# Attention and feed-forward kernel: unit 2 projected from unsplit weights in two chunks, units and weight splits moved among the first slots, one transpose moved in slot 28

## The chip, the cores and the metric

One core of one Trainium2 chip runs the whole program. The metric is the device time of one execution in microseconds (us), from the launch of the program on the core to its end. The kernel before was timed three times; a profile of one more execution goes with it.

The engines carry the names of the profile: PE is TensorE (matmuls), DVE is VectorE, ACT is ScalarE, POOL is GpSimd, and SP (SyncE) issues the DMA transfers. All five run at once, each works off its own list in order, and they wait for one another by semaphores.

## What is computed

The input is one sequence `x` of 1024 rows of 256. Cut to what matters, in float32:

```python
q, k, v = x @ Wq.T, x @ Wk.T, x @ Wv.T      # 16 heads of q, 4 of k and v, 128 wide
q = q * cos + rotate_half(q) * sin          # the same for k
qf, kf = elu(q) + 1, elu(k) + 1
for s in range(1024):                       # linear attention, causal
    state += kf[s][:, None] * v[s][None, :]
    z += kf[s]
    out[s] = (qf[s] @ state) / (qf[s] @ z + 1e-6)
x = layernorm(x + out @ Wo.T)
x = layernorm(x + (silu(x @ w1q.T) * (x @ w3q.T)) @ w2q.T)   # weights rounded to -s, 0, s
```

## The kernel before

**Split numbers.** Most products are made of two parts: each operand is stored as a high half (`_hi`, a rounded copy that ScalarE makes) and a low half (`_lo`, what is left, a subtraction of VectorE or GpSimd), and TensorE adds three products, low by high, high by high, high by low. A few early products are made from the unsplit float32 numbers instead ("raw").

**Tiles.** The 1024 rows are 4 pairs of two chunks of 128. The weights of k and q come in pieces K, Q0, Q1, Q2 and Q3 (each 256 x 512), V is that of v, and 6 to 9 are the four pieces of `Wo`. A unit is one piece times one pair: unit 0 is k of pair 0, units 1 to 4 are the four groups of q (four heads each) of pair 0, unit 5 is k of pair 1, and so on. Every unit passes through this chain:

- `project(u)` on TensorE into two banks of PSUM, 24 matmuls, or `project_raw(u)`, unsplit, chunk by chunk, 16 matmuls for each chunk;
- `swap_halves(u)` on ScalarE: PSUM to `by_sin`, the halves of the head swapped (two operations, called swap(u) below);
- `times_sin(u)` on GpSimd, `by_sin` times the table;
- `times_cos(u)` on VectorE, from PSUM to `by_cos`, which also sets the bank free for the next unit: `project(u)` of units above 3 waits for `times_cos(u-1)`;
- `rotated(u)` on VectorE, `by_cos` plus `by_sin` (rotation(u) below), `exps(u)` on ScalarE, and `feature(u)` on VectorE, into `qf` or `kft`.

The units 0 and 1 go through the same chain in chunks (the functions `first_...`), with the products held in PSUM.

**Slots.** The main loop has 32 slots, 8 for each pair: slot n is pair n // 8, group (n % 8) // 2, chunk n % 2. In a slot TensorE makes `scores(n)` (key by query, from `q_hi`, `q_lo`, `kt_hi`, `kt_lo`), then the `items(n)` of that slot (projections of later units, v, transposes of k, in pair 3 the feed-forward part), `out_project(n-2)`, `turn_attn(n-1)` (transposes of the attention's output) and `attend(n)`: masked scores by v, queries by the state, and one matmul that makes the update of the state from the transposed k. `attend(n)` needs `mask(n)` of VectorE, which needs `scores(n)`. VectorE does in slot n `split_attn(n-2)` (at_lo(n-2)), `normalise(n-1)`, `mask(n)`, and then its part for the units and splits. ScalarE does at_hi(n-2), the exponentials, q_high(n+1) and the swaps, the copies of v and k and the high halves of weights. GpSimd does q_low(n+1), the products with sine and the low halves of most weights. The order in each engine's list is written out by hand, in four functions `slot(n)` and the lists ahead of and behind the loop. Where a slot is named below (L numbers are those of the code before), the code is at L573 to L665 for TensorE, L832 to L918 for ScalarE, L1189 to L1320 for VectorE and L1407 to L1466 for GpSimd.

**Transfers.** SP loads x, K, the tables, Q0, Q1, V, Q2, the constants, Q3, 6, x of pair 1 and its tables. `SLOT` says where a piece lies: pieces 7, 8 and 9 go where Q1, Q2 and Q3 lie, so each waits until that piece is split. `HIGH`, `BY_POOL` and `BY_DVE` give the order in which the halves of the pieces are made, for the counts in `wait_split`.

**Slot 28.** In it TensorE transposes the rows of pair 2 after the first layernorm (`turn_x1`) into the bank `at_ps`, which `turn_attn(27)` writes next; that waits until ScalarE and VectorE have read the bank (x1t_hi, x1t_lo), and `attend(28)` stands behind it.

## Time and profile before

| what | us |
|---|---|
| median of 3 runs | 280.99 (280.97 to 283.45) |
| the profiled execution, its time | 280.64 |
| the profiled execution, its span (first to last instruction) | 278.8 |
| busy: PE, DVE, ACT, POOL | 260.6, 223.8, 152.2, 146.1 |
| mean granted clock of TensorE | 0.995 of full speed |

The span is the part that the trace sees; 1.84 us of the profiled execution's own time lie around it. Busy times are sums over instructions. A row of the timeline gives the start in us from the span's start, the length, the engine, the line, what is written and read, the shape, and, in brackets, how long the engine sat idle before it and whose work ended the idle time. A row for PE with x24 would be 24 records; a float32 product that isn't split makes several records. Matmul rows overlap a little, since their ends are modelled.

### The profile page before, as it was taken

How to read it: one execution, taken by the hardware profiler on the slowest of the kernel's cores; microseconds unless marked ns; L12 is line 12 of the kernel's file. 1: busy time of each engine (PE TensorE's matmuls, PEld its weight loads, DVE VectorE, ACT ScalarE, POOL GpSimd, SP SyncE). 2: the span in 40 equal slices, each digit the busy share in tenths (PEclk: the TensorE clock that was granted, in tenths of full speed). 3: DMA queues.
4: the chain of work that ended last, by engine and by line, in shares of the span. 5: the costliest groups of instructions: out<-in, count | busy, mean ns of one | idle time of the engine just before them, and what ended most of it. 6: DMA issues, size and time to landing. Idle time of an engine off the chain costs nothing.

```text
span 278.8 us, 5366 instructions
## 1 busy us (share of the span) xinstructions
PE 260.6 (93%) x2040; PEld 247.7 (89%) x2040; DVE 223.8 (80%) x405; ACT 152.2 (55%) x227; POOL 146.1 (52%) x99
## 2 busy tenths in 40 slices
PE   8988798989999999999999999999999899998990
PEld 8957587978999999999999999999999799997980
DVE  2877979699995879978959699899798678547893
ACT  4687864956473765574734554827334544432652
POOL 0798775994853525519425445395444334223561
PEclk9999999999999999999999999999999999999997
DMA  7962430107200010000000000000000000100012
GB/s 230 339 203 78 133 133 1 41 0 254 86 0 2 0 40 1 2 0 2 1 0 2 1 2 0 4 0 2 0 2 0 0 2 0 41 0 2 1 38 75
DMA packets 9032, 11.99 MB, mean 43 GB/s; under 512 B 518, under 2 KB 6448, under 8 KB 9008
## 3 DMA queue, kind: packets, MB, share of 16 engines
q1 hardware_dynamic: 9008, 11.67, 12.9%
q8 instruction: 16, 0.26, 0.4%
q14 instruction: 8, 0.07, 0.1%
HBM read 10.61 MB, written 1.05 MB: 42 GB/s over the span
## 4 chain that ended last, share of the span: by engine, by line
PE 66%; DVE 8%; POOL 4%; ACT 3%; issue 2%; POOLq 0%; DVEq 0%; ACTq 0%
PE ps L530 14%; PE ps L405 12%; PE ps L496 8%; PE ps L498 8%; PE ps L477 6%; PE ps L566 5%; PE ps L515 4%; PE ps L435 2%; PE ps L584 2%; PE ps L502 2%; POOL by_sin L1379 2%; DVE qf L980 1%; ACT x_all L828 1%; DVE kft L980 1%; POOL q_lo L1384 1%
## 5 line engine op out<-in xcount | busy, mean ns | idle before, releaser
L1384 POOL TENSOR_TENSOR q_lo<-qf,q_hi 128x512 fp32r<-128x512 f32 x31 | 46.9, 1511 | 37.0 <-ACT q_hi L692 37.0
L1379 POOL TENSOR_TENSOR by_sin<-by_sin,cos_sin 128x1024 f32<-128x1024 f32 x18 | 46.0, 2556 | 34.2 <-ACT by_sin L692 34.2
L692 ACT ACTIVATE by_sin<-ps 64x1024 f32<-64x1024 f32 (+1 forms) x40 | 39.1, 978 | 28.2 <-PE ps L405 27.8
L405 PE MATMUL ps<-xc_lo,w_hi 128*128 128x256 f32 x144 | 41.0, 285 | 3.9 <-DVE by_cos L962 1.5
L498 PE MATMUL ps<-state,qf 128*128 128x129 f32 x224 | 43.3, 275 | 0.0
L405 PE MATMUL ps<-xc_hi,w_hi 128*128 128x256 f32 x144 | 40.6, 282 | 0.0
L405 PE MATMUL ps<-xc_hi,w_lo 128*128 128x256 f32 x144 | 40.6, 282 | 0.0
L1405 POOL TENSOR_TENSOR w_hi<-by_cos,w_hi 114x256 fp32r<-114x256 f32 (+1 forms) x24 | 17.4, 738 | 38.8 <-ACT w_hi L692 38.5
L530 PE MATMUL ps<-wo_hi,at_lo 128*128 128x256 f32 x124 | 35.3, 285 | 0.4 <-DVE at_lo L1069 0.4
L962 DVE TENSOR_TENSOR by_cos<-ps,cos_sin 128x1024 f32<-128x1024 f32 x18 | 22.0, 1221 | 16.8 <-ACT by_sin L692 16.7
L530 PE MATMUL ps<-wo_lo,at_hi 128*128 128x256 f32 x124 | 34.8, 281 | 0.0
L530 PE MATMUL ps<-wo_hi,at_hi 128*128 128x256 f32 x124 | 34.7, 280 | 0.0
L498 PEld LDWEIGHTS ps<-state,qf 128*128 128x128 f32 x224 | 34.0, 192 | 0.0
L405 PEld LDWEIGHTS ps<-xc_lo,w_hi 128*128 128x128 f32 x144 | 27.4, 190 | 6.9 <-issue 5.9
L969 DVE SCALAR_TENSOR_TENSOR by_cos<-by_cos,by_sin 128x1024 f32<-128x1024 f32 x18 | 29.2, 1622 | 0.1
L405 PEld LDWEIGHTS ps<-xc_hi,w_hi 128*128 128x128 f32 x144 | 27.4, 191 | 0.9
L405 PEld LDWEIGHTS ps<-xc_hi,w_lo 128*128 128x128 f32 x144 | 27.5, 191 | 0.0
L692 ACT ACTIVATE at_hi<-ps 128x512 fp32r<-128x512 f32 x31 | 18.3, 592 | 15.9 <-PE ps L515 15.8
L1069 DVE TENSOR_TENSOR at_lo<-ps,at_hi 128x512 fp32r<-128x512 f32 x31 | 21.1, 682 | 7.2 <-ACT at_hi L692 7.2
L748 ACT ACTIVATE qf<-by_cos,neg_one 128x1024 f32<-128x1024 f32 x15 | 17.3, 1151 | 17.1 <-PE ps L502 11.3
L496 PE MATMUL ps<-raw,probs 128*128 128x129 f32 x128 | 24.8, 275 | 0.0
L530 PEld LDWEIGHTS ps<-wo_hi,at_lo 128*128 128x128 f32 x124 | 23.6, 191 | 1.0 <-DVE at_lo L1069 0.6
(133 smaller groups left out, 689.7 us busy)
## 6 DMA issues: line engine op xcount, KB each, us to landing
raw_ffn<-wo_t SPq DMA_DIRECT2D x4, 512.0 KB, 3.9
raw_ffn<-wq_t SPq DMA_DIRECT2D x3, 512.0 KB, 9.8
raw_ffn<-w_t SPq DMA_DIRECT2D x2, 682.0 KB, 4.8
xt<-x_t SPq DMA_DIRECT2D x4, 256.0 KB, 5.9
cos_sin<-tables SPq DMA_DIRECT2D x4, 256.0 KB, 4.1
x_all<-x_seq SPq DMA_DIRECT2D x1, 1024.0 KB, 6.4
out<-x_all SPq DMA_DIRECT2D x8, 128.0 KB, 1.7
raw_ffn<-w_t SPq DMA_DIRECT2D x1, 570.0 KB
```

The source lines that it names most:

```text
L405: last = nc.tensor.matmul(dst[:, h, :], wp[:, k, h * P:(h + 1) * P], xp[:, k, :], start=(k == 0 and m == 0), stop=(k == KT - 1 and m == 2))
L496: last = nc.tensor.matmul(o, probs[:, h * P:(h + 1) * P], values, start=True, stop=chunk == 0)
L498: last = nc.tensor.matmul(o, qf[(GROUPS * pair + g) % 2][:, h, c * P:(c + 1) * P], state[:, g, 0:VW], start=False, stop=True)
L530: last = nc.tensor.matmul(y_ps[:, c, :], ap[:, h * P:(h + 1) * P], wp[:, hh, :], start=(hh == 0 and m == 0 and c == 0), stop=(hh == HEADS ...
L692: return nc.scalar.activation(out_ap, in_ap, ACT.Copy)
L748: nc.scalar.activation(dst, by_cos[u % 2][:, :, :], ACT.Exp, bias=neg_one[:, :]).then_inc(a_ex, 1)
L962: nc.vector.tensor_tensor(by_cos[u % 2][:, :, :], unit_ps(u), table(pair, 0), ALU.mult).then_inc(v_cos, 1)
L969: nc.vector.scalar_tensor_tensor(by_cos[u % 2][:, :, :].rearrange(flat), by_cos[u % 2][:, :, :].rearrange(flat), 1.0, by_sin[u % 2][:, :, ...
L1069: nc.vector.tensor_tensor(lo, at_ps, hi.bitcast(F32), ALU.subtract).then_inc(v_al, 1)
L1379: nc.gpsimd.tensor_tensor(by_sin[u % 2][:, :, :], by_sin[u % 2][:, :, :], sin, ALU.mult).then_inc(g_sin, 1)
L1384: nc.gpsimd.tensor_tensor(q_lo[n % 2][:, :, :], qf[(GROUPS * pair + g) % 2][:, :, c * P:(c + 1) * P], q_hi[n % 2][:, :, :].bitcast(F32), A ...
L1405: nc.gpsimd.tensor_tensor(g_lo[i % HC][0:n, :], gate[i % 2][0:n, :], g_hi[i % HC][0:n, :].bitcast(F32), ALU.subtract).then_inc(f_gl, 1)
```

## The change

- Unit 2 (group 1 of q, pair 0, piece Q1) is projected with `project_raw(2)` ahead of slot 0, directly behind unit 1, in place of the split `project(2)`, which stood behind the two chunks of v. Its banks are 4 and 5, and its chain runs in chunks (`first_swap`, `first_times_sin`, `first_times_cos`, `first_rotated`, `first_exps`, `first_feature`). Its products lie in SBUF: `by_cos[0]` and `qf[1]`, not PSUM as for units 0 and 1.
- The second chunk of v goes into bank 0; `project(3)` waits until it is copied, and slot 0 doesn't any more.
- `project(3)` moves from slot 0 to slot 1, behind `project_v_raw(2)`, which moves there from slot 2. In slot 2 `out_project(0)` stands ahead of the items.
- Weight splits: the high and low halves of Q1 move from ahead of slot 0 into slot 3, those of Q2 to the end of the start (high) and slot 0 (low), those of Q3 into slot 1. The low half of 7 moves from GpSimd in slot 2 to VectorE in slot 3, that of 8 from slot 3 to slot 4, that of 9 from slot 4 to slot 5. The high halves of V and 9 move one slot later. Q1 takes the place in memory that Q3 had, so the pieces 7, 8, 9 now follow Q2, Q3, Q1.
- VectorE: `first_k_low(1)` moves behind `mask(0)`; `times_cos(3)` moves from slot 1 to slot 2, behind the low half of x; in slot 4 of pair 0 `times_cos(6)` stands ahead of `rotated(5)`.
- Slot 28: `attend(28)` stands ahead of `turn_attn(27)`.

```diff
-            return ps[:, 6 * u + c, :].rearrange("p (r t) -> p r t", r=REP)
+            return ps[:, (0, 6, 4)[u] + c, :].rearrange("p (r t) -> p r t", r=REP)
+
+        def cos_part(u, c):
+            return chunk_ps(u, c) if u < 2 else by_cos[0][:, :, chunk_of(c)]
+
+        def exp_part(u, c):
+            return chunk_ps(u, c) if u < 2 else qf[1][:, :, chunk_of(c)]
...
-        SLOT = {K: 0, Q0: 1, V: 2, Q1: 3, Q2: 4, Q3: 5, 6: 6, 7: 3, 8: 4, 9: 5}
-        HIGH = [K, Q0, Q1, Q2, Q3, 6, 7, 8, V, 9]
-        BY_POOL = [K, Q0, Q1, Q2, Q3, 7, 8, 9]
-        BY_DVE = [6, V]
+        SLOT = {K: 0, Q0: 1, V: 2, Q2: 3, Q3: 4, Q1: 5, 6: 6, 7: 3, 8: 4, 9: 5}
+        HIGH = [K, Q0, Q2, Q3, 6, 7, Q1, 8, V, 9]
+        BY_POOL = [K, Q0, Q2, Q3, Q1, 8, 9]
+        BY_DVE = [6, 7, V]
...
-                if n:
+
+                if n and n != 28:
                     turn_attn(n - 1)
                 attend(n)
+                if n == 28:
+                    turn_attn(n - 1)
...
             project_raw(1)
+            project_raw(2)
             project_v_raw(0)
             project_v_raw(1)
-            project(2, 0)
-            project(2, 1)
...
             first_exps(1, 0)
+            first_swap(2, 0)
+            q_high(0)
+            first_swap(2, 1)
+            first_exps(1, 1)
             copy_v(0)
-            q_high(0)
-            split_weight(Q2)
-            copy_v(1)
-            first_exps(1, 1)
-            swap_halves(2)
             first_k_high(1)
             q_high(1)
+            split_weight(Q2)
             copy_k(0, at_ps)
+            first_exps(2, 0)
+            first_exps(2, 1)
+            copy_v(1)
             copy_k(1, ps[:, 7, :])
-            split_weight(Q3)
-            exps(2)
```

**VectorE in slots 2 and 3.** `at_lo` is split_attn, `den` to `attn` is normalise, `probs` the mask, `xc_lo1` the low half of x of pair 1, L962 and L980 are times_cos. Before, from mask(2) on:

```order
L1047 TENSOR_TENSOR probs<-ps,const 128x512
L969 SCALAR_TENSOR_TENSOR by_cos1<-by_cos1,by_sin1 128x1024
L946 TENSOR_TENSOR xc_lo1<-xt1,xc_hi1 128x512
L962 TENSOR_TENSOR by_cos0<-ps,cos_sin0 128x1024
L1069 TENSOR_TENSOR at_lo<-ps,at_hi 128x512
L1053 TENSOR_SCALAR den<-ps 128x4
L1056 TENSOR_TENSOR state<-ps,state 128x129
L1058 RECIPROCAL rden<-den 128x4
L1063 TENSOR_TENSOR attn<-ps,rden 128x512
L1047 TENSOR_TENSOR probs<-ps,const 128x512
```

Of the change, from mask(2) on:

```order
L1069 TENSOR_TENSOR probs<-ps,const 128x512
L964 TENSOR_TENSOR xc_lo1<-xt1,xc_hi1 128x512
L980 TENSOR_TENSOR by_cos1<-ps,cos_sin0 128x1024
L987 SCALAR_TENSOR_TENSOR by_cos1<-by_cos1,by_sin1 128x1024
L980 TENSOR_TENSOR by_cos0<-ps,cos_sin0 128x1024
L1091 TENSOR_TENSOR at_lo<-ps,at_hi 128x512
L1075 TENSOR_SCALAR den<-ps 128x4
L1078 TENSOR_TENSOR state<-ps,state 128x129
L1080 RECIPROCAL rden<-den 128x4
L1085 TENSOR_TENSOR attn<-ps,rden 128x512
L1069 TENSOR_TENSOR probs<-ps,const 128x512
L998 SCALAR_TENSOR_TENSOR qf0<-qf0,by_cos1 128x1024
```

times_cos of unit 3 (`by_cos1<-ps`) stood in slot 1, ahead of these rows, and now follows the low half of x; the rotation follows it, and only then comes times_cos of unit 4.

**GpSimd from the start into slot 4.** `w_lo` and `wo_lo` are low halves of weights, `q_lo` is q_low, `by_sin` is times_sin. Before, from q_low(1) on:

```order
L1384 TENSOR_TENSOR q_lo1<-qf0,q_hi1 128x512
L1361 TENSOR_TENSOR w_lo<-raw_ffn,w_hi 128x1024
L1384 TENSOR_TENSOR q_lo0<-qf1,q_hi0 128x512
L1379 TENSOR_TENSOR by_sin1<-by_sin1,cos_sin0 128x1024
L1384 TENSOR_TENSOR q_lo1<-qf1,q_hi1 128x512
L1379 TENSOR_TENSOR by_sin0<-by_sin0,cos_sin0 128x1024
L1361 TENSOR_TENSOR wo_lo<-raw_ffn,wo_hi 128x1024
L1384 TENSOR_TENSOR q_lo0<-qf0,q_hi0 128x512
L1379 TENSOR_TENSOR by_sin1<-by_sin1,cos_sin1 128x1024
L1361 TENSOR_TENSOR wo_lo<-raw_ffn,wo_hi 128x1024
L1437 MEMSET raw 128x8x2
```

Of the change, from q_low(1) on:

```order
L1413 TENSOR_TENSOR q_lo1<-qf0,q_hi1 128x512
L1390 TENSOR_TENSOR w_lo<-raw_ffn,w_hi 128x1024
L1413 TENSOR_TENSOR q_lo0<-qf1,q_hi0 128x512
L1390 TENSOR_TENSOR w_lo<-raw_ffn,w_hi 128x1024
L1408 TENSOR_TENSOR by_sin1<-by_sin1,cos_sin0 128x1024
L1413 TENSOR_TENSOR q_lo1<-qf1,q_hi1 128x512
L1408 TENSOR_TENSOR by_sin0<-by_sin0,cos_sin0 128x1024
L1413 TENSOR_TENSOR q_lo0<-qf0,q_hi0 128x512
L1408 TENSOR_TENSOR by_sin1<-by_sin1,cos_sin1 128x1024
L1390 TENSOR_TENSOR w_lo<-raw_ffn,w_hi 128x1024
L1466 MEMSET raw 128x8x2
L1413 TENSOR_TENSOR q_lo1<-qf0,q_hi1 128x512
```

The low half that stood ahead of q_low(1) (Q2) now follows it; in slot 3, behind times_sin of unit 5 (`by_sin1` with `cos_sin1`), stands the low half of Q1 where that of piece 8 stood, and piece 7's is gone from this list.

## Rows read from the trace of the kernel before

**Rows 1.** the page, busy time of the engines, and one of its groups (last: mean ns)
```profile
PE 260.6 (93%) x2040; PEld 247.7 (89%) x2040; DVE 223.8 (80%) x405; ACT 152.2 (55%) x227; POOL 146.1 (52%) x99
...
L962 DVE TENSOR_TENSOR by_cos<-ps,cos_sin 128x1024 f32<-128x1024 f32 x18 | 22.0, 1221 | 16.8 <-ACT by_sin L692 16.7
```

**Rows 2.** busy us in two stretches: length, PE, PEld, DVE, ACT, POOL, PEclk, DMA
```profile
20.00:72.40 52.40, 46.10 (x346) 41.47 (x345) 44.94 (x59) 36.03 (x45) 39.76 (x19) 1.00 0.31 97
72.40:248.00 175.60, 174.06 (x1407) 169.41 (x1408) 143.70 (x263) 89.87 (x135) 84.13 (x56) 1.00 0.02 6
```

**Rows 3.** the chain that ended last: start us, us, what
```profile
57.09 3.34 POOL by_sin L1379
...
66.06 1.14 DVE w_lo L952
...
72.44 1.66 PE ps L405 x12
```

**Rows 4.** timeline of POOL: start us, us, engine, line, operation [idle before]
```profile
25.49 1.72 POOL L1384 TENSOR_TENSOR q_lo<-qf,q_hi 128x512 fp32r<-128x512 f32 x1
...
32.35 1.27 POOL L1384 TENSOR_TENSOR q_lo<-qf,q_hi 128x512 fp32r<-128x512 f32 x1 [1.82 <-ACT q_hi L692]
...
60.36 2.40 POOL L1361 TENSOR_TENSOR wo_lo<-raw_ffn,wo_hi 128x1024 fp32r<-128x1024 f32 x1
62.72 2.26 POOL L1384 TENSOR_TENSOR q_lo<-qf,q_hi 128x512 fp32r<-128x512 f32 x1
```

**Rows 5.** timeline of DVE
```profile
24.20 1.88 DVE L1034 TENSOR_TENSOR kt_lo<-kft,kt_hi 128x512 fp32r<-128x512 f32 x1
26.00 0.68 DVE L1047 TENSOR_TENSOR probs<-ps,const 128x512 f32<-128x512 f32 x1
...
43.68 0.68 DVE L1069 TENSOR_TENSOR at_lo<-ps,at_hi 128x512 fp32r<-128x512 f32 x1
...
45.95 1.22 DVE L980 SCALAR_TENSOR_TENSOR qf<-qf,by_cos 128x1024 f32<-128x1024 f32 x1
...
61.49 2.36 DVE L980 SCALAR_TENSOR_TENSOR kft<-kft,by_cos 128x1024 f32<-128x1024 f32 x1
...
67.12 0.68 DVE L1069 TENSOR_TENSOR at_lo<-ps,at_hi 128x512 fp32r<-128x512 f32 x1
```

**Rows 6.** timeline of PE, start and first slots
```profile
5.48 7.64 PE L381 MATMUL ps<-xt,raw 128*128 128x128 f32 x64
12.96 3.60 PE L417 MATMUL ps<-raw,xt 128*128 128x512 f32 x8
17.84 0.35 PE L405 MATMUL ps<-xc_lo,w_hi 128*128 128x256 f32 x1 [1.28 <-POOL w_lo L1361]
...
22.51 0.36 PE L405 MATMUL ps<-xc_lo,w_hi 128*128 128x256 f32 x1
...
26.74 1.16 PE L496 MATMUL ps<-v,probs 128*128 128x129 f32 x8 [1.12 <-DVE probs L1047]
...
27.88 0.48 PE L477 MATMUL ps<-q_hi,kt_lo 128*128 128x512 f32 x1
...
40.46 0.60 PE L515 MATMUL ps<-const,attn 128*128 128x128 f32 x4
...
67.85 0.38 PE L530 MATMUL ps<-wo_hi,at_lo 128*128 128x256 f32 x1 [0.41 <-DVE at_lo L1069]
```

**Rows 7.** timeline of ACT
```profile
37.56 2.05 ACT L692 ACTIVATE by_sin<-ps 64x1024 f32<-64x1024 f32 x2 [3.34 <-PE ps L405]
...
40.65 1.05 ACT L692 ACTIVATE wo_hi<-raw_ffn 128x1024 fp32r<-128x1024 f32 x1
```

**Rows 8.** timelines of PE, then DVE, slot 28
```profile
223.35 0.63 PE L515 MATMUL ps<-const,attn 128*128 128x128 f32 x4 [1.50 <-DVE x1t_lo L1098]
...
225.75 0.48 PE L477 MATMUL ps<-q_hi,kt_lo 128*128 128x512 f32 x1
...
225.62 0.69 DVE L1069 TENSOR_TENSOR at_lo<-ps,at_hi 128x512 fp32r<-128x512 f32 x1 [0.97 <-ACT at_hi L692]
```

More of the change, by code:

```diff
@@ L174, in build @@
         p_v = sem("v_projected")
-        p_u0 = [sem(f"first_chunk_projected{u}") for u in range(2)]
+        p_u0 = [sem(f"first_chunk_projected{u}") for u in range(3)]
         p_kn = sem("k_natural_ready")
@@ L189, in build @@
         a_ex = sem("exp_ready")
-        a_sh0 = sem("first_q_chunk_swapped")
-        a_ex0 = [sem(f"first_chunk_exp_ready{u}") for u in range(2)]
+        a_sh0 = [sem(f"first_chunk_swapped{u}") for u in range(3)]
+        a_ex0 = [sem(f"first_chunk_exp_ready{u}") for u in range(3)]
         a_kh0 = sem("first_k_chunk_high_split")
@@ L209, in build @@
         v_sin = sem("first_unit_times_sin")
-        v_cos0 = [sem(f"first_chunk_times_cos{u}") for u in range(2)]
-        v_ro0 = [sem(f"first_chunk_rotated{u}") for u in range(2)]
-        v_qf0 = [sem(f"first_chunk_feature_ready{u}") for u in range(2)]
+        v_cos0 = [sem(f"first_chunk_times_cos{u}") for u in range(3)]
+        v_ro0 = [sem(f"first_chunk_rotated{u}") for u in range(3)]
+        v_qf0 = [sem(f"first_chunk_feature_ready{u}") for u in range(3)]
         v_cos = sem("unit_times_cos")
@@ L244, in build @@
         g_sin = sem("unit_times_sin")
-        g_sin0 = sem("first_q_chunk_times_sin")
+        g_sin0 = [sem(f"first_chunk_times_sin{u}") for u in range(3)]
         g_ql = sem("q_low_split")
@@ L373, in project_raw @@
                 if u:
-                    loaded(pe, Q0)
+                    loaded(pe, PIECE_OF_UNIT[u])
                 for c in range(2):
@@ L401, in project @@
                     for k in range(KT):
-                        if u < UNITS + 2 and h == 0 and k == 0:
+                        if u < UNITS + 3 and h == 0 and k == 0:
                             wait_split(pe, piece)
@@ L412, in project_v_raw @@
                 loaded(pe, V)
-                if chunk == 2:
+                if chunk == 1:
+                    pe.wait_ge(v_qf0[0], 1)
+                elif chunk == 2:
                     pe.wait_ge(a_v, 1)
@@ L599, in items @@
                         turn_k(1, ps[:, 7, :])
-                        project(3, 0)
-                        project(3, 1)
-                elif j == 1 and pair:
-                    project(unit(pair, 4), 0)
-                    project(unit(pair, 4), 1)
+                elif j == 1:
+                    if pair == 0:
+                        project_v_raw(2)
+                    u = unit(pair, 4) if pair else 3
+                    project(u, 0)
+                    project(u, 1)
                 elif j == 2 and more:
@@ L634, in slot @@
                 scores(n)
+                if n == 2:
+                    out_project(0)
                 items(n)
-                if n >= 2:
+                if n > 2:
                     out_project(n - 2)
@@ L725, in first_exps @@
                     act.wait_ge(v_ro0[u], 1)
-                nc.scalar.activation(chunk_ps(u, c), by_cos[u][:, :, chunk_of(c)], ACT.Exp,
+                nc.scalar.activation(exp_part(u, c), by_cos[u % 2][:, :, chunk_of(c)], ACT.Exp,
                                      bias=neg_one[:, :]).then_inc(a_ex if c else a_ex0[u], 1)
@@ L751, in q_high @@
                 pair, g, c = pgc(n)
-                if n == 0:
-                    act.wait_ge(v_qf0[1], 1)
+                if n in (0, 2):
+                    act.wait_ge(v_qf0[unit(pair, g + 1)], 1)
                 else:
@@ L849, in slot @@
                     q_high(n + 1)
-                if j == 0:
+                if j == 0 and pair:
                     swap_halves(unit(pair, 3))
@@ L853, in slot @@
                     copy_v(2 * pair + 1)
+                if n == 1:
+                    split_weight(Q3)
+                    split_weight(6)
+                    swap_halves(3)
+                if n == 2:
+                    split_x(1)
                 if (n == 2) if pair == 0 else (j == 1):
@@ L1012, in first_rotated @@
                     dve.wait_ge(v_cos0[u], 1)
-                    dve.wait_ge(g_sin0, u)
+                    if u:
+                        dve.wait_ge(g_sin0[u], 1)
                 cols = chunk_of(c)
-                nc.vector.scalar_tensor_tensor(by_cos[u][:, :, cols], chunk_ps(u, c), 1.0, by_sin[u][:, :, cols],
+                nc.vector.scalar_tensor_tensor(by_cos[u % 2][:, :, cols], cos_part(u, c), 1.0,
+                                               by_sin[u % 2][:, :, cols],
                                                ALU.add, ALU.add).then_inc(v_ro if c else v_ro0[u], 1)
@@ L1210, in slot @@
                     else:
-                        rotated(2)
+                        first_k_low(1)
+                        first_rotated(2, 0)
+                        first_rotated(2, 1)
+                        first_feature(2, 0)
                 if j == 1:
                     if pair == 0:
-                        feature(2)
-                        times_cos(3)
+                        first_feature(2, 1)
                     else:
@@ L1230, in slot @@
                     else:
+                        split_x(1)
+                        times_cos(3)
                         rotated(3)
-                        split_x(1)
                         times_cos(4)
@@ L1246, in slot @@
                     feature(unit(pair, 4))
-                    if more:
+                    if more and pair:
                         rotated(nxt)
@@ L1315, in _ @@
             first_feature(1, 0)
+            first_times_cos(2, 0)
             first_q_low()
             first_rotated(1, 1)
+            first_times_cos(2, 1)
             first_feature(1, 1)
-            times_cos(2)
-            first_k_low(1)
             dve.wait_ge(s_const, 16)
@@ L1448, in _ @@
             split_weight(Q0)
-            first_q_times_sin(0)
-            split_weight(Q1)
-            first_q_times_sin(1)
-            split_weight(Q2)
-            times_sin(2)
+            for u in (1, 2):
+                first_times_sin(u, 0)
+                first_times_sin(u, 1)
             for n in range(SLOTS):
```

69 lines of the change are left out of this document (37 added, 32 removed).

## Prediction

> **What bounds the kernel now.** I read the page first: TensorE is busy for 260.6 of 278.8 us [rows 1]. Then the busy time by stretch [rows 2]: from 72.4 to 248 us TensorE lacks 1.5 us, from 20 to 72.4 us it lacks 6.3 (52.4 less 46.1). So the first slots are where an order can gain or lose, and whatever they gain or lose is carried to the end, since from 72.4 on TensorE follows itself. The chain that ended last says who holds TensorE before 72.4: where I show it, from 57 us to the first projection of slot 7, it runs through GpSimd and VectorE, not through TensorE [rows 3]. The timelines say why. The same VectorE operation (128x1024, both inputs in SBUF) takes 1.22 us at 45.95, where GpSimd is idle, and 2.36 at 61.49, where GpSimd is at work [rows 5]. GpSimd's low split began at 60.36 and ended at about 62.72; VectorE's 2.36 us are the rest of that split and then its own 1.13. GpSimd's next, of 1.27 us when alone (32.35), took 2.26 at 62.72: it waited for VectorE's end at 63.85 [rows 4, 5]. So the two take turns: an operation of GpSimd and one of VectorE with two SBUF inputs never run together, and who asked first is next. An operation of VectorE with an input in PSUM keeps its 0.68 (26.00) while GpSimd works (25.49 to 27.2) [rows 4, 5]. I call this the shared turn. Its prices [rows 4, 5]: 2.36 for a GpSimd operation of 1024 columns (60.36 to 62.72), 1.25 of 512, 1.13 for VectorE's 1024, 0.60 for its 512 (0.68, of which 0.08 overlap the next).
>
> The Trainium skill (SBUF — State Buffer, "Who interferes with whom") says that VectorE with two SBUF inputs and a GpSimd operation that reads SBUF exclude each other for a whole instruction, whatever the size. The row of 24.20 agrees (only 512 columns, 1.88 us) [rows 5]. This speaks against the change: for units 0 and 1 the rotation in chunks reads PSUM and takes no turn, for unit 2 it reads by_cos and by_sin and takes two. If chunks took none, the sum below would be about 1.2 lower.
>
> From 45.95 (feature(3)) to the end of V's low split at 67.12 the turn is all but full: VectorE has seven operations there (3 features, 3 rotations, V), 7.9; GpSimd has q_low x3 (3.75), times_sin x2 and the low splits of 8 and 9 (9.4): 21.1 of 21.2 us. Behind V's split VectorE makes at_lo(4) at 67.12, for which out_project(4) waits until 67.85 [rows 3, 5, 6].
>
> **The change, part by part.** The sum is made against the profiled execution: span 278.8, time 280.64, so 1.84 around it; the median of the runs is 280.99.
>
> Start. The two raw units take 5.48 to 12.96, 3.6 us each after the loads; V's two chunks 3.60 [rows 6]. The third raw unit adds 3.6 and the split projection(2) of 24 matmuls, 2.87, goes: +0.7 of work, but without the wait of 1.28 at 17.84 [rows 6]. Raw work then ends at 16.6, V's at 20.15, and scores(0) begins. On VectorE q_low(0) now meets GpSimd's times_sin of unit 2's first chunk and ends at 19.9, so the second chunk of unit 1 is complete at 22.0; mask(0) follows it at once, at 21.9 instead of 26.00 [rows 5]. attend(0) begins at 22.7 instead of 26.74 [rows 6]. But its last matmul needs the first k copied: at ScalarE copy_v, k_high, q_high, Q2's high split and copy_k stand behind exp(1,1), until 24.4. And scores(1) needs q_low(1), at 24.4 to 25.0: it begins at 25.0, where it began at 27.88 [rows 6] with projection(3), 2.9 us, already done. 25.0 + 2.9 = 27.9: the start gains nothing.
>
> Slots 0 and 1. In the shared turn now stand k_low(1) until 23.1, rotation(2,0), q_low(1), rotation(2,1), then Q2's low split, which stood ahead of slot 0 and now can't begin before its high half is there at 23.9. Its turn comes at 25.55 and ends at 27.9. Projection(3) waits for it: 27.95 to 30.9 (before: 22.51 [rows 6]); v of chunk 2, 1.8 us, is made in the gap. q_low(1) and rotation(2,0) ask within 0.1 us of each other; the other way round copy_v(1) is late instead and projection(3) begins at 29.3. I take the order with the smaller loss; the other adds 0.8 behind slot 3.
> Feature(2,0) waits behind Q2's split until 28.5, so q_high(2), Q3's and 6's high splits at ScalarE end at 31.2. On the turn: q_low(2) to 30.5, feature(2,1) to 31.1, Q3's low split to 33.45, 6's low split to 34.6. In the kernel before, times_cos(3) stood ahead of 6's split; now it stands behind it.
>
> Slot 2. Behind the split: at_lo(0) 34.6, normalise(1) and mask(2), as from at_lo at 43.68 to the feature at 45.95, 2.27 [rows 5]: 36.85. x's low split, 0.7 with its wait for times_sin(3), and times_cos(3), 1.22 [rows 1]: 38.7. Projection(4) waits for that: 38.75 to 41.6. TensorE has by then done all that it had done at 40.46, the transposes of slot 2 [rows 6]: +1.15. It waits for 0.6 in front of attend's last matmul, 1.1 at out_project(0), which now stands ahead and waits for at_lo(0), and 2.0 in front of projection(4).
>
> Slot 3. swap(4) takes 2.05 [rows 7], 41.75 to 43.8; behind it at ScalarE copy_v(2) 0.5, 7's high split 1.0 [rows 7] and at_hi(1) 0.6: at_lo(1) at 45.95 (before 43.68), feature(3) at 48.2 (before 45.95) [rows 5]: +2.25.
>
> From feature(3) to V's low split. Before 21.1 in the turn. Now Q1's split stands where 8's did and 8's where 9's did, at the same price; new are 7's on VectorE, 1.13, and 9's, for which GpSimd asks at 68.2, ahead of V's at 69.3: 2.36. 21.1 + 3.5 = 24.6, and I find no gap in it: 48.2 + 24.6 = 72.8 instead of 67.12: +5.7. at_lo(4) follows and out_project(4) begins at 73.5 instead of 67.85 [rows 6]. The changed order in slot 4 (times_cos(6) ahead of rotation(5)) moves no work.
>
> Slot 6. swap(7) ends at 74.15, behind exp(6), k_high and q_high(7), which wait for the rotation(6) of 69.35; so times_sin(7) (asked at 74.2) now gets its turn before feature(6) (75.1), which ends at 77.75; times_cos(7) 77.7 to 78.9, where the chain has TensorE's projection at 72.44 [rows 3]: +6.5. Slots 7 to 27 aren't edited and TensorE bounds them: 0.
>
> Slot 28. The 1.50 us in which TensorE waited for x1t_lo at 223.35 [rows 8] is now filled by attend(28), about 2 us (223.8 to 225.75 [rows 8]), whose mask is made before x1t_lo. The next wait would be out_project(27)'s for at_lo(27), ready at 226.3 [rows 8], while TensorE asks at about 228: no loss. -1.5.
>
> Not costed: DMA order. Q1 in its new slot is issued as before, V, issued after it, was there at 12.96 [rows 6], so the raw unit doesn't wait; 7, 8 and 9 are loaded after the splits that free their slots, each some 4 us or more before their high split; if one were late by 1 us, ScalarE would pass it on to at_hi.
>
> Sum: 280.64 + 6.5 - 1.5 = 285.6 us.
> Bounds: the other order at the first tie +0.8, and slot 28 giving nothing +1.5: 287.9. Downward, rotation(5) asks 0.3 us after times_sin(6); the other way round 8's split comes later and V's ends at 70.8: -2.0. If 9's also falls behind V's, its 2.36 leaves the chain. Nothing excludes a gain at the start: that bound is the second rival.
>
> **The rivals.**
> 1. The ties fall the other way. For it: margins of 0.1, 0.3 and 1.1 us, in a walk of 50 us. Against: two of them have to turn. 6.5 - 2.0 - 2.36 = 2.1, less 1.5: 281.3 (with one of them 283.2 or 283.6).
> 2. The other side, faster: GpSimd keeps Q2's split off projection(3). For it: mask(0) is 4 us earlier, and the waits of 1.28 at 17.84 and 1.12 at 26.74 go [rows 6]. It decides at Q2's low split: if that has ended by 25.0, projection(3) follows scores(1), swap(3) and times_cos(3) are done 2.9 earlier, before 6's split, and the later turn is reached so early that 3.5 more of it stays under TensorE's work. Then -1.28 - 1.12 + 0.7 = -1.7, less 1.5: 277.4. Against: Q2's high half can't be there before 23.9, and the turn is full later anyway.
> 3. The losses come but slot 28 gives nothing, because at_lo(27), mask(29) or the gates hold TensorE: 287.1. For it: attn(28) still waits for the transposes. Against: over 1.5 us between at_lo(27) and its use.
> TensorE's granted clock is 1.00 from 20 to 248 us [rows 2], with 6.3 us of waits in the first 52; with longer waits a fall from 2.4 towards 1.2 GHz isn't excluded by any row; a stretch of 5 us at half clock, with 4 us of matmuls in it, would cost up to 4. I keep that in the upper end.
> The Trainium skill (TensorE: Matmul & The Clock Gate, "HAM oscillation") warns that a kernel whose TensorE waits often can lose clock; by the rows of this case 12% of waiting did not do it.
>
> **How the numbers follow.** Forecast 0.54, rival 1 0.26, rival 2 0.14, rival 3 0.06. A measurement tells about 1% from no change, that is 278.2 to 283.8. Slower by over 1%: 0.51 of the forecast (its own range is 283.6 to 287.8), 0.08 of rival 1 and rival 3, 0.65. Within 1%: 0.18 of rival 1, 0.03 of the forecast, 0.01 of rival 2, 0.22. Faster: 0.13. The range from 280.6 to 287.8 takes in most of rival 1 and leaves out rival 2 and little above.
>
> **What would show it.** In the profile of the changed kernel: mask(0) near 22, but projection(3) not before 27.5, held by Q2's low split of GpSimd; times_cos(3) ending near 38.7 with TensorE waiting for it; feature(3) near 48; GpSimd and VectorE alternating without a gap until V's low split ends near 73; the first projection of slot 7 near 79; no wait of TensorE between the transposes of x1 and attend(28). The forecast is wrong if V's low split ends before 70, or if projection(3) begins before 26.

## The result and the profile after

The changed kernel takes 288.1 us (median of 4 runs, 287.45 to 289.05), the kernel before 281.01 in the same comparison. The ratio is 1.0244, with a 95% interval of 1.0204 to 1.0283: slower, above the 285.6 forecast and 0.3 above the range. The four executions took 287.45, 287.58, 288.61 and 289.05 us, at mean granted clocks of 0.989, 0.989, 0.978 and 0.982; the second one was profiled.

The page of the changed kernel: span, busy time of the engines, then TensorE's granted clock in 40 slices of the span.

```profile
span 285.6 us, 5392 instructions
...
PE 263.0 (92%) x2048; PEld 250.0 (88%) x2048; DVE 227.6 (80%) x409; ACT 152.4 (53%) x230; POOL 144.1 (50%) x99
...
PEclk9999799999999999999999999999999999999997
```

TensorE is busy 2.4 us longer than before [rows 1], though by the prediction the work grew by 0.7. The fifth slice, from 28.6 to 35.7 us, reads 7: its clock fell there. The windows of TensorE around that place say when (length, busy us, granted clock, DMA share, GB/s):

```profile
27.20:29.10 1.90, 0.02 (x1) 1.00 0.40 98
29.10:31.10 2.00, 2.00 (x13) 0.74 0.48 169
31.10:33.50 2.40, 2.40 (x13) 0.50 0.00 0
33.50:36.00 2.50, 2.50 (x25) 1.00 0.38 83
```

Behind 1.9 us in which TensorE had nothing to do, the clock is at its lower level (1.2 of 2.4 GHz) for about 3.3 us. The timeline of TensorE shows what was hit, and the waits that remain:

```profile
29.08 0.36 PE L412 MATMUL ps<-xc_lo,w_hi 128*128 128x256 f32 x1 [1.93 <-ACT v L703]
...
29.99 0.33 PE L412 MATMUL ps<-xc_hi,w_hi 128*128 128x256 f32 x1
...
30.55 0.41 PE L412 MATMUL ps<-xc_hi,w_hi 128*128 128x256 f32 x1
...
33.51 0.60 PE L522 MATMUL ps<-const,attn 128*128 128x128 f32 x4
...
41.37 0.36 PE L412 MATMUL ps<-xc_lo,w_hi 128*128 128x256 f32 x1 [2.55 <-issue]
...
80.95 0.35 PE L412 MATMUL ps<-xc_lo,w_hi 128*128 128x256 f32 x1 [1.22 <-DVE by_cos L980]
```

Projection(3) begins at 29.08, where it began at 22.51 [rows 6]. Its first matmuls follow one another after 0.12 us, those from 30.3 on after 0.21; it ends at 33.5, 4.4 us behind its start. Projection(4) waits 2.55 us and begins at 41.37 (forecast 38.75), and the first projection of slot 7 at 80.95, where it began at 72.44 [rows 3].

VectorE's timeline, with the rows that answer to [rows 5]:

```profile
21.75 0.68 DVE L1069 TENSOR_TENSOR probs<-ps,const 128x512 f32<-128x512 f32 x1
...
22.94 4.54 DVE L1036 SCALAR_TENSOR_TENSOR by_cos<-by_cos,by_sin 128x512 f32<-128x512 f32 x2
...
31.66 3.26 DVE L970 TENSOR_TENSOR wo_lo<-raw_ffn,wo_hi 128x1024 fp32r<-128x1024 f32 x1 [1.30 <-ACT wo_hi L703]
...
39.94 1.21 DVE L980 TENSOR_TENSOR by_cos<-ps,cos_sin 128x1024 f32<-128x1024 f32 x1
...
50.94 1.22 DVE L998 SCALAR_TENSOR_TENSOR qf<-qf,by_cos 128x1024 f32<-128x1024 f32 x1
...
71.33 3.40 DVE L970 TENSOR_TENSOR w_lo<-raw,w_hi 128x1024 fp32r<-128x1024 f32 x1
74.65 0.68 DVE L1091 TENSOR_TENSOR at_lo<-ps,at_hi 128x512 fp32r<-128x512 f32 x1
```

mask(0) is at 21.75 instead of 26.00. The two rotations of unit 2 (x2) take 4.54 us, and feature(3) comes at 50.94 instead of 45.95. V's low split asks at 71.33 and takes 3.40, so at_lo(4) begins at 74.65 instead of 67.12. GpSimd's timeline shows on whom VectorE waited, the rows that answer to [rows 4]:

```profile
22.84 1.32 POOL L1413 TENSOR_TENSOR q_lo<-qf,q_hi 128x512 fp32r<-128x512 f32 x1 [1.73 <-ACT q_hi L703]
24.12 2.82 POOL L1390 TENSOR_TENSOR w_lo<-raw_ffn,w_hi 128x1024 fp32r<-128x1024 f32 x1
...
31.47 2.36 POOL L1390 TENSOR_TENSOR w_lo<-raw_ffn,w_hi 128x1024 fp32r<-128x1024 f32 x1
...
70.29 3.36 POOL L1390 TENSOR_TENSOR wo_lo<-raw_ffn,wo_hi 128x1024 fp32r<-128x1024 f32 x1
```

q_low(1) has the turn until 24.1, then one rotation, then Q2's low split until 26.9, then the other rotation. Q3's low split (31.47 to 33.83) stands ahead of 6's on VectorE, 9's (70.29 to 73.65, of which the first 1.0 is its own wait) ahead of V's.

Slot 28, TensorE, answers to [rows 8]:

```profile
229.72 0.60 PE L547 MATMUL ps<-const,x_all 128*128 128x128 f32 x4
...
232.16 0.60 PE L522 MATMUL ps<-const,attn 128*128 128x128 f32 x4
232.52 0.48 PE L484 MATMUL ps<-q_hi,kt_lo 128*128 128x512 f32 x1
```

No wait is left there: the transposes of x1 at 229.72, attend(28), the attention's transposes at 232.16, scores(29) at 232.52. From the transposes of x1 to those scores it is 2.80 us; attend(28) itself takes 2.0 of them, and the 1.50 us of [rows 8] are gone.

### The profile page after: what moved, and what is told of

It is laid out like the page before. It is cut to its first block, busy times and chain, and to the rows that moved or that the text cites. A ratio compares the mean times of both kernels' runs of the same rounds, so it can differ in the third digit from the quotient of the medians.

```text
span 285.6 us, 5392 instructions
## 1 busy us (share of the span) xinstructions
PE 263.0 (92%) x2048; PEld 250.0 (88%) x2048; DVE 227.6 (80%) x409; ACT 152.4 (53%) x230; POOL 144.1 (50%) x99
## 4 chain that ended last, share of the span: by engine, by line
PE 74%; DVE 14%; issue 5%; ACT 5%; POOL 1%; POOLq 0%; DVEq 0%; ACTq 0%
PE ps L412 17%; PE ps L537 14%; PE ps L503 8%; PE ps L505 8%; PE ps L484 6%; PE ps L573 5%; PE ps L522 4%; PE ps L444 2%; DVE by_cos L1036 2%; PE ps L591 2%; ACT by_sin L703 2%; PE ps L509 2%; DVE by_cos L987 2%; PE ps L671 2%; DVE w_lo L970 1%
## 5 line engine op out<-in xcount | busy, mean ns | idle before, releaser
L1408 POOL TENSOR_TENSOR by_sin<-by_sin,cos_sin 128x1024 f32<-128x1024 f32 x17 | 41.8, 2460 | 39.4 <-ACT by_sin L703 39.4
L412 PE MATMUL ps<-xc_lo,w_hi 128*128 128x256 f32 x136 | 39.5, 290 | 8.2 <-issue 5.0
L412 PE MATMUL ps<-xc_hi,w_lo 128*128 128x256 f32 x136 | 39.1, 288 | 0.0
L412 PE MATMUL ps<-xc_hi,w_hi 128*128 128x256 f32 x136 | 39.1, 288 | 0.0
L980 DVE TENSOR_TENSOR by_cos<-ps,cos_sin 128x1024 f32<-128x1024 f32 x17 | 20.8, 1221 | 20.0 <-ACT by_sin L703 19.9
L412 PEld LDWEIGHTS ps<-xc_lo,w_hi 128*128 128x128 f32 x136 | 26.6, 195 | 11.5 <-issue 10.6
L1091 DVE TENSOR_TENSOR at_lo<-ps,at_hi 128x512 fp32r<-128x512 f32 x31 | 21.2, 683 | 9.0 <-ACT at_hi L703 9.0
L537 PEld LDWEIGHTS ps<-wo_hi,at_lo 128*128 128x128 f32 x124 | 23.6, 190 | 5.2 <-DVE at_lo L1091 5.0
L412 PEld LDWEIGHTS ps<-xc_hi,w_hi 128*128 128x128 f32 x136 | 26.6, 196 | 0.8
L412 PEld LDWEIGHTS ps<-xc_hi,w_lo 128*128 128x128 f32 x136 | 26.7, 196 | 0.0
L987 DVE SCALAR_TENSOR_TENSOR by_cos<-by_cos,by_sin 128x1024 f32<-128x1024 f32 x17 | 25.6, 1508 | 0.0
L761 ACT ACTIVATE qf<-by_cos,neg_one 128x1024 f32<-128x1024 f32 x14 | 16.1, 1152 | 14.7 <-PE ps L509 11.3
```

Source lines behind the costliest of these rows:

```text
L412: last = nc.tensor.matmul(dst[:, h, :], wp[:, k, h * P:(h + 1) * P], xp[:, k, :], start=(k == 0 and m == 0), stop=(k == KT - 1 and m == 2))
L537: last = nc.tensor.matmul(y_ps[:, c, :], ap[:, h * P:(h + 1) * P], wp[:, hh, :], start=(hh == 0 and m == 0 and c == 0), stop=(hh == HEADS ...
L980: nc.vector.tensor_tensor(by_cos[u % 2][:, :, :], unit_ps(u), table(pair, 0), ALU.mult).then_inc(v_cos, 1)
L987: nc.vector.scalar_tensor_tensor(by_cos[u % 2][:, :, :].rearrange(flat), by_cos[u % 2][:, :, :].rearrange(flat), 1.0, by_sin[u % 2][:, :, ...
L1091: nc.vector.tensor_tensor(lo, at_ps, hi.bitcast(F32), ALU.subtract).then_inc(v_al, 1)
L1408: nc.gpsimd.tensor_tensor(by_sin[u % 2][:, :, :], by_sin[u % 2][:, :, :], sin, ALU.mult).then_inc(g_sin, 1)
```

## The experiments

All are compared with the kernel before, run in the same series. Medians of the kernel before lay between 280.88 and 281.03. By the walk I mean the prediction's list of starts, slot by slot.

Executions begin up to half a us apart: mask(0) is at 21.75 in the profile of the changed kernel, at 22.22 and 21.23 in the next two. So where profiles are compared, the distance from mask(0) to feature(3) says more than the start of feature(3): it is 29.19 us in the changed kernel.

### What lies above the walk: the clock

**Filling one wait.** Between `project_v_raw(2)` and `project(3)` of the changed kernel:

```diff
+                        for _ in range(8):
+                            nc.tensor.matmul(ps[:, 1, 0:P], ones[:, :], ones[:, :], start=True, stop=True)
```

> The changed kernel, with 8 matmuls of ones (nothing reads them) between project_v_raw(2) and project(3), where TensorE waits 1.93 us. Theory (the 1.9 us by which the changed kernel is later than the forecast are mostly TensorE at half clock in project(3), 4.4 instead of 2.9 us, and that fall comes of the wait ahead of it): granted clock 1.00 from 29 to 33.5 us, project(3) in 2.9 us, total 1.2 to 1.6 us less than the changed kernel, 286.5. Rival (the fall has another cause, or the work behind waits for the shared turn anyway): clock still 0.5 to 0.75 there, or clock whole and less than 0.4 us gained.

Measured: 288.07 us (ratio 1.0254, 1.0217 to 1.0291), nothing gained. The reason is in the windows of TensorE:

```profile
36.00:40.70 4.70, 1.65 (x12) 1.00 0.27 93
40.70:45.30 4.60, 4.54 (x25) 0.63 0.00 0
```

Projection(3) now took 2.95 us at the whole clock and began at 29.56. But the wait ahead of projection(4) was 2.96 us, and the clock fell behind that one: projection(4) took 4.45 us, and from mask(0) to feature(3) it was 29.61 us, 0.4 more than without the filling. In this execution the fall stands at the next projection. That fits the theory but doesn't prove that the filled wait kept the fall off projection(3): the version with slot 28 as before (below) had waits of 1.98 and 2.98 us at the same places, unfilled, and no fall in its profile. The one execution here with a granted clock of 0.994 took 286.58 us. The median does not bear out that this one filled wait gives 1.5 us.

**Filling four waits.** The same ahead of projections 3, 4, 5 and 6. From slot 2 on the matmuls add zeros to the output's sums, since every other bank is in use. By the traces one takes 0.24 us (8 of them 1.95), twice what the expectation says:

```diff
+            def cover(count):
+                for _ in range(count):
+                    nc.tensor.matmul(y_ps[:, 0, 0:P], zeros[:, :], ones[:, :], start=False, stop=False,
+                                     skip_group_check=True)
...
                 if n == 2:
                     out_project(0)
+                    cover(9)
+                if n in (3, 4):
+                    cover(4)
```

> The changed kernel with matmuls that change nothing (ones into a bank that the next projection starts anew, or zeros added to the output's sums) in the four waits of TensorE ahead of projections 3, 4, 5 and 6: 8, 9, 4 and 4 of them, some 0.12 us each. Theory (what lies above the walk is TensorE at half clock for 3.3 us, once or twice in an execution, behind a stretch in which it waits much): no fall of the granted clock before slot 8, executions within 0.5 us of one another, median 286.2 to 287.0 where the changed kernel has 288.1. Rival (the falls come whatever the waits are, or the filling costs as much): median 287.8 or more, executions still 1.5 us apart.

Measured: 285.91 us (285.85 to 287.11), ratio 1.0184 (1.0162 to 1.0206), by work that nobody needs. The median is lower than the theory gave, and the executions lie 1.3 us apart, not 0.5. The medians lie 2.2 us apart; by the two ratios against the kernel before it is 0.006 of 281, 1.7 us, and their intervals just touch. No execution of the changed kernel was under 287.45, none of this one over 287.11. Windows of TensorE in its profiled execution (285.88 us):

```profile
28.00:36.00 8.00, 7.51 (x60) 1.00 0.35 119
36.00:44.00 8.00, 7.05 (x62) 1.00 0.02 7
44.00:60.00 16.00, 15.32 (x124) 1.00 0.01 2
60.00:82.00 22.00, 18.14 (x132) 0.92 0.60 195
```

The clock is whole up to 60 us and feature(3) comes at 49.35 instead of 50.94; 0.52 of that is the earlier start. From mask(0) to feature(3) it is 28.12 us instead of 29.19, and 28.12 is also what the unfilled version with slot 28 as before has, whose clock did not fall there. So the filling cost nothing here, and the fall at projection(3), which made the projection 1.5 us longer, moved feature(3) by 1.07: a part of it vanished under the low split of 6 on VectorE.

One fall is left, in 60 to 82 us, where nothing was filled. It hit out_project(4), from 73.8 to 76.5, and cost nothing that is kept: from the end of V's low split (73.13) to the first projection of slot 7 (79.35) it is 6.22 us, as in the changed kernel (74.73 to 80.95), since that projection waits for times_cos(7) anyway. What a fall costs depends on what waits for the matmuls that it hits. Over all executions the filling is worth 1.7 to 2.2 us of the 7.1 lost, 1.07 of them in the profiled one.

**The copy of v ahead of the exponential.** ScalarE idled 2.05 us ahead of unit 2's second exponential, with `copy_v(1)` behind it.

```diff
             first_exps(2, 0)
-            first_exps(2, 1)
             copy_v(1)
+            first_exps(2, 1)
```

> The changed kernel, with ScalarE's copy_v(1) ahead of the exponential of unit 2's second chunk instead of behind it. Theory (the tie of q_low(1) and rotation(2,0) holds that exponential back to 27.5, and with it copy_v(1) and project(3)): copy_v(1) at about 25.4, project(3) at 27.2, when Q2's low half is there, instead of 29.08, no wait ahead of it and clock 1.00; 1.9 us from the start of project(3) and 1.5 us of clock, so that feature(3) comes 3 us earlier, 284.9 to 285.5. Rival (ScalarE's place of the copy is hidden behind 6's low split on VectorE, which waits for Q3's): under 1 us gained, 287 or more.

Measured: 286.92 us in the median, but the four executions are 284.76, 285.26, 288.58 and 289.03. The profiled one (284.76, clock whole up to 250 us) did all that the theory said: projection(3) at 27.06 without a wait, feature(3) at 48.23. The mean granted clocks fit the two groups: 0.993 and 0.994 in the executions near 285, 0.969 in both near 289. The median alone would have left this open; the same edit with waits filled tests it:

> The same filling (1, 9, 4 and 4 matmuls) in the kernel with the early copy_v(1), whose executions lay at 284.8, 285.3, 288.6 and 289.0. Theory (the four executions differ in how often the clock fell): all executions near 284.8 to 285.3. Rival (another cause of the 3.5 us): still two groups, median above 286.

Measured: 285.28 us (284.84 to 286.45), ratio 1.0146 (1.0129 to 1.0163). The executions near 289 are gone. The highest, which was profiled, had one fall between 36 and 44 us (granted clock 0.79 there) and one after 60 us. The first came behind a wait of 1.81 us ahead of out_project(0) that was not filled, and it hit the filling:

```profile
35.34 0.38 PE L538 MATMUL ps<-wo_hi,at_lo 128*128 128x256 f32 x1 [1.81 <-DVE at_lo L1102]
...
37.15 3.46 PE L644 MATMUL ps<-ones,zeros 128*128 128x128 f32 x18
40.37 0.36 PE L413 MATMUL ps<-xc_lo,w_hi 128*128 128x256 f32 x1
```

The nine matmuls took 3.46 us, 2.17 at the whole clock, and projection(4) stood behind them: from mask(0) to feature(3) it is 28.02 us, where the profile without filling and without a fall has 26.50. So the 3.5 us between the two groups go with the clock, and filling is not free: at the lower clock it holds up what stands behind it.

**The rotations of unit 2 from PSUM.**

```diff
-            return chunk_ps(u, c) if u < 2 else by_cos[0][:, :, chunk_of(c)]
+            return chunk_ps(u, c)
...
-                    pe.wait_ge(v_cos, 3)
+                    pe.wait_ge(v_ro, 3)
```

> The changed kernel, with unit 2's product with cosine left in PSUM as in units 0 and 1, so that its two rotations have one input in SBUF; attend(0) then waits for the rotations, since it writes those banks. Theory (two SBUF inputs take turns with GpSimd, one doesn't): the two rotations take 1.3 us together instead of 4.54, end at 24.2, Q2's low split follows q_low(1) at once and ends at 26.5, project(3) begins at 27.2 to 28 with the clock whole; attend(0) 1.3 us later; 285 to 286. Rival (the 4.54 us are those of the strided chunks, not of GpSimd): rotations still over 2 us each, time as the changed kernel or above.

Measured: 286.22 us (ratio 1.0211, 1.0173 to 1.025), a little above the 285 to 286 of the theory. VectorE and GpSimd in it:

```profile
22.75 1.28 DVE L1036 SCALAR_TENSOR_TENSOR by_cos<-ps,by_sin 128x512 f32<-128x512 f32 x2
```

```profile
22.65 1.32 POOL L1413 TENSOR_TENSOR q_lo<-qf,q_hi 128x512 fp32r<-128x512 f32 x1 [1.73 <-ACT q_hi L703]
23.93 2.38 POOL L1390 TENSOR_TENSOR w_lo<-raw_ffn,w_hi 128x1024 fp32r<-128x1024 f32 x1
```

With one input in PSUM the two rotations take 1.28 us together while GpSimd works beside them, instead of 4.54; Q2's low split takes its plain 2.38. Projection(3) begins at 27.48, without a wait. The median is 1.9 us below the changed kernel's, though the intervals of the two ratios overlap, and this profile still has two falls of the clock, at projection(4) and after 60 us. What the edit shows beyond doubt is the 4.54 against 1.28 us.

### The stretch from feature(3) to V's low split

**Adding an operation to the kernel before.** In slot 3, ahead of the low half of 8, the same subtraction into a buffer that nothing reads:

```diff
                 if n == 3:
+                    pool.wait_ge(a_w, HIGH.index(8) + 1)
+                    hi8, like8 = split_piece(8)[0], spare[:, :].rearrange("p (k n) -> p k n", k=REP)
+                    nc.gpsimd.tensor_tensor(like8, raw_piece(8), hi8.bitcast(F32), ALU.subtract)
                     split_weight(8)
```

> The kernel before with one more GpSimd operation ahead of the low half of piece 8 in slot 3: the same subtraction, 1024 columns, written in bfloat16 to a buffer that nothing reads. Theory (the stretch is paid in full): V's low split and the first projection of slot 7 2.2 to 2.5 us later than in the kernel before (66.0 and 72.4), time 2.2 to 2.5 more, ratio 1.008. Rival (GpSimd's work is hidden, 52% busy): ratio under 1.003.

Measured: 283.62 us, ratio 1.0093 (1.0071 to 1.0115): 2.6 us. Feature(3) is at 46.44 (before 45.95) and V's low split at 68.65 (before 65.98): it ends 23.4 us behind feature(3), where it was 21.2, so 2.2 of GpSimd's 2.36 us are paid in that stretch, on an engine that is busy 52% of the span [rows 1]. In this profile (284.47 us, the highest of the four) TensorE loses clock as well, which the profile of the kernel before did not:

```profile
60.00:66.00 6.00, 4.73 (x21) 0.55 0.00 0
66.00:77.00 11.00, 11.00 (x84) 0.93 0.68 214
```

That adds to the price: the first projection of slot 7 is at 76.25, 3.3 us further behind feature(3) than before, where 2.2 to 2.5 were expected. The execution with the highest clock (0.994) took 282.63.

**Taking an operation out of the changed kernel's stretch.** GpSimd's low half of 9 in slot 6 instead of slot 5:

```diff
-                if n in (4, 5):
-                    split_weight(n + 4)
+                if n in (4, 6):
+                    split_weight(8 + (n == 6))
```

> The changed kernel with GpSimd's low half of piece 9 in slot 6, behind q_low(7), instead of slot 5. Theory (between feature(3) and V's low split GpSimd and VectorE take turns without a gap, so each operation there is paid in full): V's low split ends 2.2 to 2.4 us earlier than in a changed kernel whose clock fell as often, near 71.5; at_lo(4) and out_project(4) as much earlier, though times_sin(7) and q_low(7) may give a part back behind it; time 1 to 2.4 less. Rival (TensorE or ScalarE set that stretch): V's split at most 1 us earlier, time the same.

Measured: 287.96 us, ratio 1.025 (1.0221 to 1.0279): no change in the median. From feature(3) (52.48) to the end of V's low split (74.06) it is 21.6 us, where the changed kernel has 23.8 (50.94 to 74.73): the 2.2 us of the theory. The waits of TensorE in it (us in total, times, longest) show where they went:

```profile
PE ps L484 <- POOL q_lo L1413: 2.0, 1, 2.0
```

q_low(8) now stands behind 9's split, times_sin(7) and the low half of k at GpSimd, and scores(8) wait 2.0 us for it. The expectation named that risk and undersized it. Not all is given back: scores(8) begin 34.79 us behind feature(3) (87.27), where the changed kernel has 35.72 (86.66), and scores(28) are still 0.9 nearer. What hides this 0.9 in the profiled execution (288.08) is a second fall of the clock, at projection(4), which put feature(3) 1.07 us later, and a start 0.47 later. Whether the other executions gained is not shown.

**Q1's halves in the gaps of slot 0.** Together with the early copy of v:

```diff
-        HIGH = [K, Q0, Q2, Q3, 6, 7, Q1, 8, V, 9]
-        BY_POOL = [K, Q0, Q2, Q3, Q1, 8, 9]
+        HIGH = [K, Q0, Q2, Q1, Q3, 6, 7, 8, V, 9]
+        BY_POOL = [K, Q0, Q2, Q1, Q3, 8, 9]
...
             first_exps(2, 0)
-            first_exps(2, 1)
             copy_v(1)
+            split_weight(Q1)
+            first_exps(2, 1)
...
                 if n == 0:
                     split_weight(Q2)
+                    split_weight(Q1)
```

> The changed kernel with copy_v(1) earlier, as tried before, and with both halves of Q1 made in the gaps of slot 0 that the trace shows (ScalarE 1.6 us idle, GpSimd 2.4 us idle behind Q2's low split) instead of slot 3. Theory (as above: 2.36 us leave the full stretch): V's low split ends near 70, 2 us or more ahead of the kernel with the early copy alone (72.0 in the execution without a fall of the clock); span near 281 with the clock whole. Rival (that stretch is set by swap, cosine and projection through ScalarE and TensorE): under 1 us.

Measured: 287.14 us, ratio 1.0203 (1.0171 to 1.0235). From feature(3) (51.67) to the end of V's split (75.25) it is 23.6 us: only 0.2 less, although 2.36 us of GpSimd's work had left. The rival is right here. VectorE's timeline shows the second bound:

```profile
59.56 1.64 DVE L998 SCALAR_TENSOR_TENSOR qf<-qf,by_cos 128x1024 f32<-128x1024 f32 x1
62.80 1.23 DVE L980 TENSOR_TENSOR by_cos<-ps,cos_sin 128x1024 f32<-128x1024 f32 x1 [1.59 <-ACT by_sin L703]
63.94 2.38 DVE L987 SCALAR_TENSOR_TENSOR by_cos<-by_cos,by_sin 128x1024 f32<-128x1024 f32 x1
```

In slot 4 the change put times_cos(6) ahead of rotation(5). times_cos(6) waits for projection(6) and swap(6); with the turn free, VectorE idles 1.59 us while the rotation, ready long before, stands behind it.

**The same with slot 4's order as before.**

```diff
-                    if more and pair:
+                    if more:
                         rotated(nxt)
                     if more:
                         times_cos(nxt + 1)
-                    if pair == 0:
-                        rotated(nxt)
```

> The changed kernel with both halves of Q1 in the gaps of slot 0, the early copy_v(1), and on VectorE in slot 4 rotation(5) ahead of times_cos(6), as in the kernel before. Theory (with Q1's split out of the stretch the turn is no longer full, and what is left is the rotation waiting in VectorE's list behind a product that waits for TensorE and ScalarE): VectorE no longer idles 1.6 us ahead of times_cos(6), V's low split ends 1 to 1.5 us nearer to feature(3) than without this edit (22.1 to 22.5 us behind it, where it was 23.5). Rival (the exponential or the split of 8 takes its place): still over 23.

Measured: 285.65 us (285.34 to 286.56), ratio 1.017 (1.015 to 1.019). VectorE in slot 4:

```profile
57.88 1.65 DVE L998 SCALAR_TENSOR_TENSOR qf<-qf,by_cos 128x1024 f32<-128x1024 f32 x1
59.45 1.21 DVE L987 SCALAR_TENSOR_TENSOR by_cos<-by_cos,by_sin 128x1024 f32<-128x1024 f32 x1
61.12 1.23 DVE L980 TENSOR_TENSOR by_cos<-ps,cos_sin 128x1024 f32<-128x1024 f32 x1 [0.46 <-ACT by_sin L703]
```

The rotation runs at 59.45, straight behind the feature, and V's low split ends 22.6 us behind feature(3) instead of 23.6, at the edge of the 22.1 to 22.5 expected. The 1.59 us of idle time became 0.46. Of Q1's 2.36 us 1.2 are gained in all; in both versions GpSimd idles 2.72 us ahead of times_sin(6), waiting for swap(6).

### Slot 28

In the changed kernel with slot 28 as before, and, the other way, in the kernel before with slot 28 alone changed (this edit is shown):

```diff
-                if n:
+                if n and n != 28:
                     turn_attn(n - 1)
                 attend(n)
+                if n == 28:
+                    turn_attn(n - 1)
```

> The changed kernel with slot 28 as before (turn_attn(27) ahead of attend(28)). Theory: the wait for x1t_lo comes back with 1.5 us and nothing behind absorbs it: 1.4 to 1.6 us over the changed kernel, 289.6. Rival (VectorE sets the pace behind slot 28 and gives it back): within 0.5 us of the changed kernel.

> The kernel before with slot 28 alone changed (attend(28) ahead of turn_attn(27)). Theory: the wait of 1.50 us goes and nothing else moves: 1.4 to 1.6 us less than the kernel before, ratio 0.9945 to 0.995, span near 277.3. Rival (VectorE gives it back behind slot 28): ratio above 0.998.

Measured: 289.17 us for the first (ratio 1.031, 1.0277 to 1.0342), 1.1 us over the changed kernel, and 279.48 us for the second (ratio 0.9944, 0.9931 to 0.9956; span 277.3), 1.4 us under the kernel before. The wait came back with its old length in the first:

```profile
228.72 0.60 PE L547 MATMUL ps<-const,x_all 128*128 128x128 f32 x4
230.83 0.41 PE L522 MATMUL ps<-const,attn 128*128 128x128 f32 x2 [1.50 <-DVE x1t_lo L1118]
```

The first falls short of its 1.4 by the medians; by the two ratios it is 0.0066 of 281, 1.9 us. Executions of either kernel lie 1.6 and 1.8 us apart, so the time doesn't decide it; the wait in the trace does. Its profiled execution had no fall in the first slots. That makes it the cleanest check of the walk: with mask(0) at 21.79 and projection(3) at 29.13, as in the changed kernel, it reached feature(3) at 49.91, the end of V's split at 73.7 and the first projection of slot 7 at 79.90. One row of VectorE and one of GpSimd in it are used below:

```profile
37.25 1.75 DVE L962 TENSOR_TENSOR xc_lo<-xt,xc_hi 128x512 fp32r<-128x512 f32 x1
```

```profile
37.19 1.25 POOL L1411 TENSOR_TENSOR q_lo<-qf,q_hi 128x512 fp32r<-128x512 f32 x1
```

The second version of this section, the kernel before with slot 28 changed, is the only one here that beats both kernels.

## Why the prediction was wrong, step by step

The direction and the place were right; the size fell short by 2.5 us. Two terms of the sum failed: the first tie, which went the other way and cost 1.7 us instead of 0.8, and the clock, which stood at 0 and cost 1.0 in the profiled execution and, by their lower clocks, more in two others. A third, the full stretch, was 0.8 too long and hid a part of that.

- **Start gains nothing.** Right. mask(0) at 21.75 (forecast 21.9), scores(1) at 24.5 (25.0), and projection(3), already done before, still ahead.
- **The tie of q_low(1) and rotation(2,0).** I took the order with the smaller loss. GpSimd asked first (22.84, VectorE 22.94), copy_v(1) was late, and projection(3) began at 29.08, where the prediction gave 29.3 for that order and 27.95 for its own. This step failed twice: in the order and in the price. The version with slot 28 as before, with the same order and no early fall, reached feature(3) at 49.91, 1.7 us behind the walk's 48.2; the prediction had priced this at 0.8. Of the 1.7, 0.4 stand ahead of at_lo(0) (34.97 for 34.6) and 1.0 are a second tie, which the walk does not have: q_low(3) asked for the turn at 37.19, x's low split at 37.25, and the split took 1.75 us instead of 0.7. The version with the early copy won that tie (0.68 us for x's split) and reached feature(3) at 48.23.
- **TensorE's clock.** This step failed too. The prediction said that 12% of waiting had not cost clock and kept a fall "in the upper end", but its upper bound, 285.6 + 0.8 + 1.5, holds no term for one. It priced a fall at up to 4 us; 5 us at half clock can't cost more than 2.5. The changed kernel waits in longer pieces (1.93, 2.55, 1.31, 1.15 us, and up to 2.61 behind; the profile of the kernel before has none over 1.42 from 20 to 72 us), and its projection(3) ran 3.3 us at the lower level: 1.5 us on the projection, 1.0 at feature(3) (50.94 against 49.91). Filling the waits gave 1.7 to 2.2 us back over all executions. The reading of the kernel before rested on one profile: two of its other executions took 283.51 and 284.72 us, at granted clocks of 0.986 and 0.982.
- **Slots 2 and 3.** Feature(3) at 50.94, forecast 48.2. Of the 2.7 us, 1.0 is the fall of the clock and 1.7 the tie.
- **The full stretch.** Forecast 24.6 us from feature(3) to the end of V's split, measured 23.8. That there was no gap is right; the prices were a little high where the two engines alternate: the seven operations from 64.66 to 74.65 sum to 10.5 us and took 10.0. The mechanism holds for adding, where 2.2 of 2.36 us were paid in the kernel before, and for taking 9's split away, which made the stretch 2.2 shorter. It doesn't hold for Q1's split: only 0.2 came back, and 1.2 with slot 4's order undone as well. "Moves no work" was true of that edit, but it made a second bound that lay close behind the first. The runs don't show how the 2.6 us that the change added there (21.2 to 23.8) divide between the two.
- **Slot 6.** From V's end to times_cos(7)'s end forecast 6.1 us; measured 74.73 to 80.8, 6.1, with times_sin(7) ahead of feature(6) as said.
- **Slots 7 to 27.** Forecast 0. The lag was 8.51 at 80.95 and 8.47 at the transposes of x1 (229.72 against 221.25).
- **Slot 28.** Forecast -1.5; the wait of 1.50 us went in one direction and came back in the other. As a time it is 1.4 on the kernel before.

Put together for the profiled execution: 285.6 + 1.7 for the tie + 1.0 for the clock - 0.8 for the stretch = 287.5, and it took 287.58. That lies inside the range, and so does the other execution with a granted clock of 0.989 (287.45). The two at 0.978 and 0.982 (288.61, 289.05) lift the median to 288.1. What starts a fall is not settled: executions of one kernel differ, all falls seen before slot 8 came behind unfilled waits of 1.8 to 3.0 us but waits of 1.98 and 2.98 us also passed without one, and the kernel before, with 6.3 us of waits in 52, had none in its profile.
